# Fourth column tile normalised behind the last query's low part, with GpSimd's row sums behind it

**Profiler page.** One profiled execution on the slowest core, in us unless ns is written; L12 is line 12 of the kernel. 1 busy time (PEld: TensorE's weight loads), 2 busy tenths in 40 slices (PEclk: granted clock), 3 DMA queues, 4 the chain that ended last, 5 costly groups with the idle time before them and its releaser, 6 DMA issues.

```text
span 819.0 us, 13300 instructions
## 1 busy us (share of the span) xinstructions
PE 808.8 (99%) x4206; PEld 690.0 (84%) x4206; DVE 632.4 (77%) x1211; ACT 346.6 (42%) x699; POOL 180.8 (22%) x194
## 2 busy tenths in 40 slices
PE   8999999999999999999999999999999999999998
PEld 6788888887888988899888988889888898888986
DVE  7965776889768887787977879778896788968644
ACT  5675333453335343354424445144451543425432
POOL 3379003665022020220203102120021300222000
PEclk9999999999999999999999999999999999999999
DMA  8397627594128752288323882347813577135621
GB/s 286 104 316 244 225 76 271 180 315 166 52 84 251 243 169 82 91 254 251 117 102 91 261 274 66 102 127 251 273 41 116 165 239 249 46 108 174 189 82 52
DMA packets 81447, 139.01 MB, mean 170 GB/s; under 512 B 10240, under 2 KB 19584, under 8 KB 81408
## 3 DMA queue, kind: packets, MB, share of 16 engines
q1 hardware_dynamic: 81408, 138.56, 52.3%
HBM read 116.47 MB, written 22.05 MB: 169 GB/s over the span
## 4 chain that ended last, share of the span: by engine, by line
PE 86%; DVE 5%; DMA 5%; issue 1%; POOL 1%; SPq 1%; ACT 0%; DVEq 0%; POOLq 0%; ACTq 0%
PE bank L1745 10%; PE bank L1744 10%; PE bank L1732 9%; PE bank L1733 9%; PE bank L1592 9%; PE bank L1591 9%; PE bank L1590 9%; PE bank L1647 5%; PE bank L1648 5%; PE bank L1649 5%; DMA kvb<-row_scales 3%; PE bank L1790 2%; PE bank L1791 2%; PE bank L1778 2%; PE bank L1779 2%
## 5 line engine op out<-in xcount | busy, mean ns | idle before, releaser
L1745 PE MATMUL bank<-down_ring,hid_lo 128*128 128x512 f32 x384 | 151.3, 394 | 0.0
L1744 PE MATMUL bank<-down_ring,hid_hi 128*128 128x512 f32 x384 | 150.4, 392 | 0.0
L885 ACT ACTIVATE snap<-bank,uscale_c 128x256 f32<-128x256 f32 x144 | 68.5, 475 | 95.0 <-PE bank L1733 94.5
L1732 PE MATMUL bank<-sz_hi,up_ring 128*128 128x256 f32 x384 | 99.4, 285 | 2.6 <-DVE full L1167 2.5
L843 ACT ACTIVATE junk<-kvb 128x512 bf16<-128x512 f32 x64 | 40.2, 628 | 141.5 <-DVE kvb L1130 111.7
L1733 PE MATMUL bank<-sz_lo,up_ring 128*128 128x256 f32 x384 | 98.3, 283 | 0.0
L1167 DVE SCALAR_TENSOR_TENSOR full<-bank,uscale_c,snap 128x256 f32<-128x256 f32 x144 | 68.8, 481 | 34.2 <-ACT snap L885 17.7
L1745 PEld LDWEIGHTS bank<-down_ring,hid_lo 128*128 128x128 f32 x384 | 72.6, 189 | 11.4
L1744 PEld LDWEIGHTS bank<-down_ring,hid_hi 128*128 128x128 f32 x384 | 72.5, 189 | 10.6
L1732 PEld LDWEIGHTS bank<-sz_hi,up_ring 128*128 128x128 f32 x384 | 72.9, 190 | 10.0 <-DVE full L1167 5.9
L1198 DVE SCALAR_TENSOR_TENSOR hid_lo<-full,hid_hi 128x512 fp32r<-128x512 f32 x96 | 66.1, 720 | 17.1 <-ACT hid_hi L908 17.1
(11 more groups left out here) (224 smaller groups left out, 1993.0 us busy)
## 6 DMA issues: line engine op xcount, KB each, us to landing
up_ring<-up_store SPq DMA_DIRECT2D x150, 256.0 KB, 3.0
down_ring<-down_store SPq DMA_DIRECT2D x96, 256.0 KB, 2.9
res<-in_x SPq DMA_DIRECT2D x8, 1024.0 KB, 5.3
out<-res SPq DMA_DIRECT2D x32, 256.0 KB, 2.0
xz<-in_x_cols SPq DMA_DIRECT2D x28, 256.0 KB, 4.0
xz<-in_x SPq DMA_DIRECT2D x24, 256.0 KB, 3.9
up_ring<-up_store SPq DMA_DIRECT2D x48, 128.0 KB, 3.2
xz<-in_up SPq DMA_DIRECT2D x16, 256.0 KB, 3.4
```

Of the source, the lines that this page charges most:

```text
L885: nc.scalar.activation(snap[:, i - 1, :], X, ACT.Copy, scale=uscale_c[:, c:c + 1]).then_inc(snapped, 1)
L1732: mm(region, sign, hi, start=(p in (1, 5, 2) and k == 0), stop=False, skip_group_check=True)
L1744: mm(banks[r][:], hid_hi[:, c % HID_SLOTS, s], sign, start=(c == 0), stop=False)
L1745: last = mm(banks[r][:], hid_lo[:, c % HID_SLOTS, s], sign, start=False, stop=(c == H - 1))
```

**Timings so far.**

| | before |
|---|---|
| time, median of 3 runs | 820.8 us (820.49 to 821.66) |
| profiled execution: its time, its span | 820.75 us, 819.0 us |
| PE (TensorE) busy | 808.8 us, 99% |
| DVE busy | 632.4 us, 77% |
| ACT (ScalarE) busy | 346.6 us, 42% |
| POOL (GpSimd) busy | 180.8 us, 22% |
| granted TensorE clock | 1.0 |

**Task.**

```python
xn = _layernorm(x)                               # x: (8, 512, 512), eight sequences
x = x + attn(xn) + ffn(xn)

def attn(X):                                     # D = 512
    Xn = layernorm(X, gamma, beta)
    Q, K, V = split(Xn @ W_in + b_in, 3)
    K, V = rotary(K), rotary(V)
    A = sum(cos_sim(K) * cos_sim(V), axis=-2)    # one weight per feature
    A = 0.5 * A + 0.5
    return (A[:, None, :] * Q) @ W_out + b_out + X

def ffn(x):                                      # hidden size 2048
    hidden = relu((x @ sign(up_w).T) * up_scale)
    return (hidden @ sign(down_w).T) * down_scale * output_scale
```

**Change tried.** For each sequence but the last of `b` = 2 to 7: the column tiles 2 and 3 are loaded at pair 6 instead of 5. The first tile is normalised behind the first join of pair 7 instead of at the end of pair 6; tiles 1 and 2 follow at the end of pair 7. The fourth tile is normalised only after the last query's low part, so GpSimd's row sums, which wait for it, come behind it too. ScalarE's three row copies no longer stand between the scalings of the queries but behind them all. The scaled outputs of the down projection go through the other slot of `kvb`, since the first one still holds the row scales.

```diff
@@ SyncE, sequence @@
-                    if j == 5 and not last:
+                    if j == 6 and not last:
                         load_col(b, 2)
                         load_col(b, 3)
@@ ScalarE, sequence @@
                 for q in range(K):
                     scaled_q(b, q)
-                    if not last and q < 3:
+                if not last:
+                    for q in range(3):
                         rows_hi(b, q)
-                if not last:
                     for k in range(K):
                         split_hi(b + 1, k, False)
                     rows_hi(b, 3)
@@ DVE @@
-            def ffn_scaled(b, r):
+            def ffn_scaled(b, r, scaled=(kb, vb)):
...
-                nc.vector.scalar_tensor_tensor(out=(kb, vb)[r % 2], in0=banks[r][:], scalar=cur[:, 2, r:r + 1],
+                nc.vector.scalar_tensor_tensor(out=scaled[r % 2], in0=banks[r][:], scalar=cur[:, 2, r:r + 1],
...
             def outputs_7(base, b, last):
                 landed(base, count[0])
-                ffn_scaled(b, 0)
-                ffn_scaled(b, 1)
-                ffn_added(b, 0)
-                ffn_added(b, 1)
+                two = kvb[:, 1, 0, :], kvb[:, 1, 1, :]
+                ffn_scaled(b, 0, two)
+                ffn_scaled(b, 1, two)
+                ffn_added(b, 0, two)
+                ffn_added(b, 1, two)
                 query_lo(b, 0)
                 query_lo(b, 1)
-                ffn_scaled(b, 2)
-                ffn_scaled(b, 3)
+                ffn_scaled(b, 2, two)
+                ffn_scaled(b, 3, two)
                 query_lo(b, 2)
-                ffn_added(b, 2)
-                ffn_added(b, 3)
+                ffn_added(b, 2, two)
+                ffn_added(b, 3, two)
                 query_lo(b, 3)
                 if not last:
+                    dve.wait_ge(res_set, b * R + R)
+                    normalise_cols(base, b, 3, False)
+                    dve.wait_ge(z_set, b * K + 2 * K)
                     for i in range(3):
                         rows_lo(b, i)
@@ DVE, behind_join @@
                 if j == 7 and not last:
-                    normalise_cols(base, b, 1, False)
+                    normalise_cols(base, b, 0, False)
@@ DVE, behind_split @@
-                if j == 6 and not last:
-                    normalise_cols(base, b, 0, False)
                 if j == 7 and not last:
+                    normalise_cols(base, b, 1, False)
                     normalise_cols(base, b, 2, False)
-                    normalise_cols(base, b, 3, False)
@@ DVE, sequence @@
-                if not last:
-                    dve.wait_ge(z_set, b * K + 2 * K)
                 outputs_7(base, b, last)
```

More of the change, by code:

```diff
@@ L1302, in ffn_scaled, with ffn_added @@
                     dve.wait_ge(res_set, b * R + (r - 1))
-                nc.vector.scalar_tensor_tensor(out=(kb, vb)[r % 2], in0=banks[r][:], scalar=cur[:, 2, r:r + 1],
+                nc.vector.scalar_tensor_tensor(out=scaled[r % 2], in0=banks[r][:], scalar=cur[:, 2, r:r + 1],
                                                in1=dscale_bc[:], op0=ALU.mult, op1=ALU.mult).then_inc(ffn_read, 1)
-            def ffn_added(b, r):
+            def ffn_added(b, r, scaled=(kb, vb)):
                 dve.wait_ge(ffn_read, b * R + (r + 1))
-                nc.vector.scalar_tensor_tensor(out=res[:, r, :], in0=(kb, vb)[r % 2], scalar=cur[:, 0, r:r + 1],
+                nc.vector.scalar_tensor_tensor(out=res[:, r, :], in0=scaled[r % 2], scalar=cur[:, 0, r:r + 1],
                                                in1=res[:, r, :], op0=ALU.add, op1=ALU.add).then_inc(res_set, 1)
```

**Forecast.** TensorE, busy 99% of the span, was taken to bound the kernel, so only its waits count. A 3 us gain at the join and 9 us of boundary waits summed to +6 us: 826.8 us, range 822.5 to 830.5.

**Effect.** The edit cost 2.0% of the run time.

| | before | changed |
|---|---|---|
| time, median | 821.03 us (820.49 to 821.66, 4 runs) | 838.05 us (836.32 to 838.67, 4 runs) |
| ratio to before | | 1.0204, 95% interval 1.0186 to 1.0221 |
| profiled execution: its time, its span | 820.75 us, 819.0 us | 836.32 us, 834.5 us |

The changed kernel is 2% slower, 17.0 us by the medians and 15.5 us by the two spans. The direction was forecast, the size was not: 826.8 us, range 822.5 to 830.5.

What follows compares the result with a forecast made beforehand.

Steps and rivals of the forecast that it cites:

- 9 us of wait at the sequences' starts: At the boundary to the next sequence, TensorE would wait about 1.8 us in each of five sequences, 9 us.
- The gain at the last join: In the last pair, DVE's join goes ahead of the first tile's normalisation: about 0.6 us per sequence, 3 us gained.
- 10.7 us of projection in which the new chain must end: At the sequence's end, TensorE's projection leaves 321.01 - 310.33 = 10.7 us from the last query's scaling.
- The chain behind the last query: At the sequence's end, scaling, low part, normalisation, three sums, copy, high splits, last low split and hand-overs: 12.5 us.
- The later tile loads: Column tiles loaded later: may add 0.5 us or nothing; not in the sum.
- The output additions: Pushed back ahead of the next sequence's first key sums: may add 0.5 us or nothing; not in the sum.
- The rival, sums that are much faster beside an idle DVE: GpSimd's sums run much faster, the chain fits into the projection, only the 3 us gain is left: 818 us; faster 0.08.

**Why the direction was right and the size wrong.**

The main cause of the 17 us is that GpSimd's four row sums, 6 us one after the other, now start only after the last query's low part and the fourth tile's normalisation. What DVE has to do behind them is held up past the end of the projection, and TensorE waits 2.8 us at the start of each of five sequences, 13.9 us in all. With everything of the change in place but the sums cut to an eighth, the kernel took 820.68 us and no such wait was left; with the late fourth tile and sums alone, and the rest undone, it took 840.15 us.

A loss of 6 us was forecast: 9 us of wait at the sequences' starts, less 3 us gained at the last join. Of the 9.5 us that the spans show beyond it, the boundary waits are 4.9, late tiles 2.4 and the clock 1.6, less 0.4 that the join gave beyond its 3; 1.0 us is in none of these counts.

- **The gain at the last join, forecast as 3 us: right.** The join's waits of the kernel before come to 3.4 us, and none is left after.
- **TensorE has 10.7 us of projection in which the new chain must end: right.** After, it is 310.31 to 320.99 us, 10.7.
- **The chain behind the last query, forecast as 12.5 us, was mis-sized; this is the step that failed first.** It measured 13.45 us (310.31 to 323.76), so the wait is 2.77 us and not 1.8: over five sequences 13.9 us where 9 were put. The scaling, the normalisation and the sums were as forecast (1.29, 1.30 and 1.74 us for the first three). What was left out is that DVE, too, has three row low parts in its program ahead of the column low parts: the forecast went from ScalarE's copy and splits straight to the last low split. The third row low part ran from 319.75 to 321.30 and the four column low parts behind it to 323.70, while ScalarE had ended its column splits at 321.79.
- **These row low parts ran beside the sums, which made them long, and that is most of what was missing.** They took 1.04, 1.55 and 1.55 us, against 0.65 each with the sums cut down. All three end 0.54 to 0.55 us after the GpSimd operation beside them ends (sums' ends at 317.35, 319.05 and 320.76; low parts' ends at 317.90, 319.60 and 321.30), so they began in earnest only when it was over. By the Trainium skill, SBUF — State Buffer, "SBUF: two separate sides", a DVE operation with two inputs in SBUF and a GpSimd operation that reads SBUF exclude each other for a whole instruction. The trace agrees, with those 0.55 us. An estimate from these rows: had the third one taken 0.65 us, it would have ended at 320.40 and the four column low parts (2.48 us) at about 322.9, a chain of 12.6 us, close to the forecast. No run shows this alone, as cutting the sums down takes away both their length and the collision.
- **The later tile loads, put at "0.5 each or nothing" and left out of the sum, cost 2.4 us in the trace.** The first normalisation waited 2.2 us for its tiles in the sequence shown, and through the last join it delayed the last down products by 0.1 to 1.0 us. With the loads put back one pair earlier that wait went, but the time stayed at 838.45 us: in that kernel's trace the clock fell behind three boundary waits instead of one and took 3.0 us more.
- **A clock at 1.2 GHz behind the new wait was not in the sum.** In the profiled execution it followed one of the five waits and cost 1.6 us; with the loads put back it followed three.
- **The output additions, put at up to 0.5 us a sequence, cost TensorE nothing here**, since the longer wait ahead of the first product hid them. They are next in line: with the column splits put ahead of the row splits on both engines, the wait ahead of the first product vanished, TensorE waited 2.2 us a sequence for the first biased keys instead, and the kernel still took 835.86 us.
- **The rival, sums that are much faster beside an idle DVE, did not come:** the first sum took 1.29 us against 1.30 before, the third 1.74 in both, where DVE was at work beside it both times.

In the profiled execution the parts are 13.9 + 2.4 + 1.6 - 3.4 = 14.5 of 15.5 us. The medians differ by 17.0, 1.5 us more. The two executions next to the median (837.9 and 838.2 us) were granted a mean clock of 0.996 and 0.993, against 0.998 in the profiled one, and 0.002 of the span is an estimated 1.7 us, so the clock can account for it; but the slowest one (838.67 us) had 0.998 too, so this stays open.

Why the fourth tile was not simply left where it was can be seen too: with the first tile moved behind the last join and nothing else, the kernel took 826.34 us, 0.53% more than before (interval 0.37 to 0.69%). DVE came 1.4 us later to the scaled outputs that stand ahead of the query low parts (303.67 against 302.28 us) and 1.9 us later to these (308.43 against 306.56), and the projection waited 5.3 us for them in all. The tail of the change takes that wait away, as DVE no longer collides with GpSimd there (two output additions took 1.40 us against 3.03 in the kernel before), and puts a longer one behind it.

**What to carry to other kernels.**

When work moves to the end of a stage, walk every engine's program in order from there to the first thing that the bounding engine waits for, and put each operation that stands ahead of it into the sum, also those on an engine that looks idle. Price operations that will run beside a GpSimd operation by a row where they do so, not by their time alone. A chain that is moved behind a late start costs all that is longer than the work still left to the bounding engine, here 13.45 against 10.7 us. Reordering its end only shifted the wait to the next dependence here; cutting the sums in it short removed the wait.

**What the runs showed of the hardware.**

- DVE and GpSimd slow each other in turn: four low splits took 2.49 us alone and 5.78 beside the sums when they were put ahead of the row splits, and in that kernel the first two sums took 1.79 and 1.73 us, against 1.29 and 1.30 where DVE waited.
- The same wait of about 2.8 us was followed by a granted clock near 0.6 over 4 us behind one of five boundaries in the changed kernel's trace and behind three of five with the loads put back; with the column splits first a wait of 2.2 us was followed by 0.59 to 0.60 behind three of five. Without such waits (the sums cut down, or the first tile alone moved) the mean granted clock was 1.0 in the whole span.
